# An attention and adapter block with shift and scale by condition: the order of transposes and value product inside PE's visits

**Trace summary.** How to read it: one execution, slowest core, us unless ns; L and a number is a source line. 1 busy time by engine, 2 the same in 40 slices (tenths; PEclk the granted TensorE clock), 3 DMA queues, 4 the chain that set the end, 5 groups by cost and what they waited for, 6 DMA issues and landing times. The chain is left out here.

```text
span 584.2 us, 12682 instructions
## 1 busy us (share of the span) xinstructions
PE 527.2 (90%) x4532; PEld 367.5 (63%) x4532; DVE 456.5 (78%) x1492; ACT 304.8 (52%) x607; POOL 175.8 (30%) x342
## 2 busy tenths in 40 slices
PE   1747899899999899999989999999999988999996
PEld 0436576566667567666657666744445677887884
DVE  4636978998988889988889888786654798779764
ACT  1521357676665766666667676564758032314040
POOL 2211022532222432323253222222564462233200
PEclk9997989999999999999999999986869999999999
DMA  6887081944846659368184684668955440404111
GB/s 214 298 109 106 10 107 25 176 64 71 115 65 80 82 122 118 60 82 108 39 102 74 78 112 69 82 81 230 293 173 173 71 168 20 151 13 145 17 72 73
DMA packets 47577, 62.08 MB, mean 106 GB/s; under 512 B 8249, under 2 KB 23929, under 8 KB 47515
## 3 DMA queue, kind: packets, MB, share of 16 engines
q1 hardware_dynamic: 47130, 60.22, 52.8%
q0 software_dynamic: 384, 1.05, 1.3%
HBM read 26.91 MB, written 8.66 MB: 61 GB/s over the span
## 5 line engine op out<-in xcount | busy, mean ns | idle before, releaser
L663 DVE CUSTOM_DVE_ANT_0 bank<-bank,tri 128x512 f32<-128x512 f32 (+3 forms) x512 | 241.0, 512 | 47.7 <-PE bank L391 43.7
L613 ACT ACTIVATE PR<-bank 128x512 f32<-128x512 f32 (+1 forms) x384 | 192.8, 528 | 75.1 <-PE bank L407 70.4
L777 POOL TENSOR_SCALAR_AFFINE_SELECT PR<-PR 128x256 f32<-128x256 f32 x256 | 97.6, 417 | 262.9 <-ACT PR L613 262.9
L391 PE MATMUL bank<-KS,QS 48*128 48x512 f32 (+3 forms) x512 | 143.8, 342 | 11.9 <-DMA KS<-KE 7.3
L407 PE MATMUL bank<-QS,KS 50*128 50x512 f32 (+3 forms) x512 | 139.6, 359 | 10.9 <-ACT PR L613 10.4
L468 PE MATMUL bank<-HT,WQ 64*128 64x512 f32 (+1 forms) x360 | 106.1, 400 | 4.0 <-POOL HT L1540 2.4
L391 PEld LDWEIGHTS bank<-KS,QS 48*128 48x128 f32 x512 | 89.0, 192 | 32.4 <-issue 15.3
L468 PE MATMUL bank<-HT,WK 64*128 64x512 f32 (+1 forms) x360 | 105.4, 400 | 0.5 <-DVE WK L1487 0.5
L407 PEld LDWEIGHTS bank<-QS,KS 50*128 50x128 f32 x512 | 82.9, 192 | 28.5 <-ACT PR L613 22.4
L447 PE MATMUL bank<-PR,V 128*17 128x512 f32 (+3 forms) x1024 | 87.6, 463 | 0.0
L663 DVE DVE_READ_ACCUMULATOR2_ANT MB<- 128x1 f32 x512 | 71.7, 140 | 0.0
(11 more groups left out here) (131 smaller groups left out, 542.1 us busy)
## 6 DMA issues: line engine op xcount, KB each, us to landing
QS<-QE SPq DMA_DIRECT2D x92, 128.0 KB, 4.7
KS<-KE SPq DMA_DIRECT2D x92, 128.0 KB, 6.9
ao_dram<-AO SPq DMA_DIRECT2D x16, 256.0 KB, 3.3
wm_late<-in_wmod SPq DMA_DIRECT2D x8, 512.0 KB, 6.0
AON<-ao_dram SPq DMA_DIRECT2D x4, 1024.0 KB, 9.4
X<-in_x SPq DMA_DIRECT2D x16, 256.0 KB, 6.8
out<-T SPq DMA_DIRECT2D x16, 256.0 KB, 2.0
XH<-in_x SPq DMA_DIRECT2D x3, 1024.0 KB, 6.6
```

The source lines that it names most:

```text
L391: mm = nc.tensor.matmul(MX[ring_bank[entry]][:, off:off + n], QS[rows(h, 48), f, j, qb * 128:(qb + 1) * 128], KS[rows(h, 48), f, j, 0:n], ...
L613: nc.scalar.activation(PR[:, gi, 2 * h + jj, FILL_OFF[s]:FILL_OFF[s] + n], ST[h][:, 0:n], ACT.Exp, scale=HD ** -0.5).then_inc(s_ex[h], 1)
L663: last = nc.vector.tensor_tensor_reduce(out=bank_[:, off:off + n], in0=bank_[:, off:off + n], in1=tri[:, L - n:L], scale=1.0, scalar=NEG, ...
L777: last = nc.gpsimd.affine_select(out=part, in_=part, compare_op=ALU.is_ge, fill=0.0, base=0, pattern=[[0, 2], [1, 128]], channel_multiplie ...
```

**Timings so far.**

- time before, median of 3 runs: 589.54 us (589.12 to 594.65)
- profiled execution, its own time: 585.93 us
- its span: 584.2 us, granted clock 0.956
- PE busy: 527.2 us (90%)
- PE weight load busy: 367.5 us (63%)
- DVE busy: 456.5 us (78%)
- ACT busy: 304.8 us (52%)
- GpSimd busy: 175.8 us (30%)
- max transposes (L430): 32, and L458's output transposes 128
- value product (L447): 1024 matmuls, 87.6 us busy

**Task.**

```python
# B, L, D, H = 4, 512, 512, 32 heads of 16; all float32
mod = (silu(c) @ wmod).reshape(4, 6, 1, -1)          # sa, ca, ga, sb, cb, gb
h = layernorm(x) * (1 + ca) + sa
q, k, v = (h @ W.T + b for the three weights), split in 32 heads
scores = einsum('bhqd,bhkd->bhqk', q, k) / sqrt(16)
att = softmax(where(causal, scores, -inf))
out = einsum('bhqk,bhkd->bhqd', att, v) @ Wo.T + bo
x = x + ga * out
h = layernorm(x) * (1 + cb) + sb
y = h @ W_base.T + b_base + alpha-weighted LoRA contributions of 4 experts
x = x + gb * y
```

**Modification.** In each of the four visits of a unit the transposes are issued ahead of the half value product that shares the visit. The waits stay attached to the calls: `pe_max_transpose` waits for the negated maxima and for the exponential that last read ST[1], `pe_out_transpose` for OE and for the DVE reader of its ring bank, `pe_pv` for the masks and for PO being copied. The other engines are unchanged.

```diff
@@ def pe_visit(pe, b, o, k, final, first):
+            if k == 1 and o >= 0:
+                pe_max_transpose(pe, b, 2 * o + 1)
             if k == 1 and not first:
                 pe_pv(pe, b, 2 * o - 1, PV_ORDER[:2])
+            if k == 7 and not final:
+                pe_max_transpose(pe, b, 2 * o + 2)
             if k == 7 and o >= 0:
                 pe_pv(pe, b, 2 * o, PV_ORDER[:2])
-            if k == 1 and o >= 0:
-                pe_max_transpose(pe, b, 2 * o + 1)
-            if k == 7 and not final:
-                pe_max_transpose(pe, b, 2 * o + 2)
             if k == 3 and not first:
+                pe_out_transpose(pe, b, 2 * o - 2)
                 pe_pv(pe, b, 2 * o - 1, PV_ORDER[2:])
-                pe_out_transpose(pe, b, 2 * o - 2)
+            if k == 9 and not first:
+                pe_out_transpose(pe, b, 2 * o - 1)
             if k == 9 and o >= 0:
                 pe_pv(pe, b, 2 * o, PV_ORDER[2:])
-            if k == 9 and not first:
-                pe_out_transpose(pe, b, 2 * o - 1)
```

**Estimate beforehand.** PE was taken to bound the kernel: 32 visits at 0.25 us add 8 us, less 1 to 2 us from DVE and a little absorbed by later waits, some 5 us net, giving 594.5 us, range 587.5 to 600.

**Effect.** Run time went up by 3.1%.

| | before | after |
|---|---|---|
| median of 6 runs each | 589.66 us (587.99 to 594.65) | 606.88 us (604.14 to 609.25) |
| ratio | | 1.031, 95% interval 1.0271 to 1.0348 |
| span of the profiled execution, granted clock | 584.2 us, 0.956 | 607.0 us, 0.943 |
| PE busy | 527.2 us (90%) | 535.3 us (88%) |
| DVE busy, ACT busy | 456.5, 304.8 us | 456.4, 304.1 us |

The kernel became 3.1% slower, 17 us in the medians. The work of DVE and ACT is the same to within 1 us. The two profiled executions lie 22.8 us apart, further than the medians: PE's idle time grew by 14.7 us between them, and its busy time by 8.1 us, as this one of before ran at a higher granted clock than this one of after. Over all runs the mean granted clock was 0.946 before (19 runs) and 0.950 after (6 runs).

A forecast was written before the change was run, and what follows sets the result against it.

The forecast's parts named there:

- The place and the mechanism of the loss: Slots 1 and 7: PE stops because the transpose writes the bank that head 1's exponential in the same slot reads.
- slots 3 and 9 would have none: Output transposes in slots 3 and 9: no new PE stop, as the ring bank is normally free by then.
- the size of the stop: Slots 1 and 7: a mean PE stop of 0.25 us, adding 8 us over 32 visits.
- how often PE stops: Slots 1 and 7: in some visits the exponential will be done, so PE does not stop there.
- when the bank comes free: Head 1's exponential ends near 321.75 in one visit, 203.60 in another; PE was free at 321.25 and came at 203.46.
- how the mean was taken: Slots 1 and 7: stops of some 0.5 us and 0.15 to 0.2 us read in two visits, mean set at 0.25 us.
- The credit for earlier output transposes: Slots 3 and 9: DVE gets them some 1.2 us earlier, gaining 1 to 2 us, bounded by PE's 2.1 us maxima waits.
- a little that later waits would absorb: After the new stops in slots 1 and 7: later waits take up a little of the added 8 us; no separate size.
- The way that the prediction gave to a faster kernel: Each visit: cheaper array turns plus DVE's earlier start save 0.1 us or more, about 583 us; over 1% faster: 0.1.

**Why the prediction was wrong.**

The main cause of the loss is a stop of PE at the transpose of the negated maxima in slots 1 and 7. It writes a score bank that ACT's exponential of the same slot is still reading. With the value product (1.27 us) in front, PE had useful work until the bank was free; with the transpose in front it stands still with that work queued behind it. PE's wait there grew from 0.3 to 15.0 us. The visits, PE's transpose and half value product at the end of these slots, grew from 1.56 to 2.14 to 2.29 us each at full clock, and together by 20.5 us between the two traces. The kernel took 606.9 us against 589.7. With the new order in these two slots alone it took 607.35 us; with it in slots 3 and 9 alone, 590.18 us.

- **The place and the mechanism of the loss were right.** The prediction named this stop, and that slots 3 and 9 would have none. Both hold.

- **The step that failed is the size of the stop: 0.25 us a visit as forecast, 0.6 to 0.7 us measured.** The sum was 32 visits at 0.25 us, 8 us. The visits grew by 0.58 to 0.73 us in most cases; 28 visits with a stop, at 0.6 us each, make 17 us, which is the difference of the medians (17.2 us). Three parts of that step were wrong: how often PE stops, when the bank comes free, and how the mean was taken.

- **How often.** The prediction said that in some visits the exponential would be done by then. PE waited at 29 of 32 transposes, among them 28 of the 30 that have a value product behind them. The reason stands in the trace of before: ACT's exponentials begin when their score matmuls end, so even an ACT with nothing else to do is not through in time.

A visit of slot 1 before the change, ACT and then PE:

```profile
310.19 0.60 ACT L613 ACTIVATE PR<-bank 128x512 f32<-128x512 f32 x1 [0.34 <-PE bank L407]
```

```profile
309.90 0.22 PE L407 MATMUL bank<-QS,KS 50*128 50x128 f32 x1
...
310.19 0.22 PE L407 MATMUL bank<-QS,KS 50*128 50x128 f32 x1
310.33 1.27 PE L447 MATMUL bank<-PR,V 128*17 128x512 f32 x16
311.54 0.28 PE L430 MATMUL bank<-ident,NM 128*32 128x128 f32 x1
311.75 0.39 PE L391 MATMUL bank<-KS,QS 48*128 48x256 f32 x1
```

ACT had idled 0.34 us, so it was not late. Head 1's score matmuls end at 310.12; its exponential starts at 310.19 and ends at 310.79, while PE was free for the visit at 310.33, 0.46 us earlier. The stop is built into the order of the slot: after head 1's score PE needs 0.2 us for the rest of the second head's parts, and ACT 0.6 us for the exponential.

- **When the bank comes free.** The prediction took half of a row of two merged exponentials (1.11 us) as the time of one. Each takes 0.60 to 0.62 us: in the visit of the changed kernel at 340 us one of 0.62 us is half of a merged row of 1.11 us, so the second begins before the first has ended. It also let the transpose start as soon as the exponential ends. In all 29 stops 0.14 us lie between that end and the start of the transpose; in the visit at 340 us they are 340.23 and 340.37, and all that PE starts between them is the transpose's weight load, at 340.34. The Trainium skill, in Perfetto Trace Analysis, section Per-engine timelines, states that an ACT instruction's reported end comes before its semaphore update has spread to all engines. The trace agrees: for 0.11 us after the end PE starts nothing.

- **How the mean was taken.** The prediction read 0.5 us and 0.15 to 0.2 us in two visits, both of slot 7 though one was called slot 1, and then set the mean at 0.25 us, nearer the smaller. The smaller came from a visit for which PE was late, after a stop of 1.5 us for ACT:

```profile
202.54 0.44 PE L407 MATMUL bank<-QS,KS 50*128 50x384 f32 x1 [1.49 <-ACT PR L613]
```

In the trace of before only 3 of the 30 visits are like it (0.21 or 0.22 us from PE's arrival to the end of the exponential), 2 at the half clock leave nothing, and the other 25 leave 0.41 to 0.60 us. With 0.14 us more in each of the 28, the trace of before gives an estimate of 16.5 us.

- **The credit for earlier output transposes, 1 to 2 us by way of DVE, did not show.** DVE's wait for the output transposes fell from 14.9 to 1.4 us, but PE's wait for the maxima, which was to shrink, did not (2.1 to 2.7 us). With the output transposes alone in front the kernel took 590.18 us, a ratio of 0.9992 (0.9951 to 1.0034). That interval is too wide to exclude 1 to 2 us, but PE's wait for the maxima was 2.5 us there too, and DVE waited longer for maximum parts instead (45.0 us against 30.9).

- **The prediction took off a little that later waits would absorb, and that did not come.** PE's wait for ACT at the score matmuls was 10.4 us before and 11.0 after, and 28 stops of some 0.6 us make up the whole difference.

- **The way that the prediction gave to a faster kernel, a saving of 0.1 us or more a visit from cheaper turns of the array between transposes and value product, is refuted in slots 3 and 9** (2.10 to 2.12 us in most visits, before and after). Where a turn was added, by putting the transpose between the two blocks of the value product, a visit grew by 0.13 us. That order took 592.31 us: the stop was gone although a transpose still stood ahead of value product matmuls. So what costs is the bank that isn't free, not the order as such.

- **A longer stop costs more.** With the changed kernel's order but the transpose waiting for the second exponential instead of the first, PE's wait was 31.0 us instead of 15.0 and the time 625.16 us instead of 606.88. The wait grew by 16.0 us and the time by 18.3 us, at a granted clock of 0.935 against 0.950.

- **The granted clock is not the cause.** It fell to 0.66 between 310 and 320 us of the changed kernel's trace, where the kernel before had 1.00; the fall came at 313 us, in a stop of 1.5 us at a score matmul. The kernel before has such a stop of 1.5 us too, up to 298.12 us, and its clock stayed at 1.00 there. The mean over the runs is 0.946 before and 0.950 after. The kernel with the transpose between the blocks had a profiled execution at 0.937 with a span of 593.8 us, the changed kernel one at 0.943 with 607.0 us. The two traces of before and after lie 22.8 us apart because PE's busy time grew by 8.1 us between them, at 0.956 and 0.943, besides 14.7 us of idle time; the medians lie 17 us apart.

The Trainium skill, in TensorE: Matmul & The Clock Gate, section The mechanism, calls matmuls a strict FIFO without reordering. The trace agrees: the value product, whose masks and bank were ready, started 0.24 us after the transpose at 340.37 and not during the 0.64 us of waiting.

**What to carry to other kernels.**

On the engine that bounds a kernel, put work that is ready between the instruction that gives another engine its input and the instruction that reuses the bank it reads; a wait of 0.3 us in the profile can be small only because something covers it. To size a stop before it exists, take from several visits the end of the reader, add the hand-over (here 0.14 us), and subtract the time at which the engine would now arrive; if the reader can't even start until that engine's own last instructions, the stop comes in every visit. Of the waits of ACT and DVE 34 us ended here, and more came back at other places (ACT's for score matmuls 70.4 to 118.5 us); where DVE's 14 us ended alone, no time was gained. The same change put 15 us of waiting on PE and cost 17.

**What the runs showed of the hardware that I had not expected.**

- At the half clock the stop can disappear: two visits of the changed kernel at 413 and 427 us took 2.82 and 2.83 us with no wait on ACT, like those of the kernel before at that clock (2.82 us). PE's last score matmuls take 0.30 us there instead of 0.22, and ACT's exponential 0.60 as before, so ACT was through when PE arrived. In three other visits at the half clock, at 112, 315 and 453 us, PE still waited 0.29, 0.24 and 0.68 us.
- A turn from value product to transpose and back costs 0.13 us where it is added by splitting the value product, but the order of the two in a visit of slots 3 and 9 makes no difference (2.10 to 2.12 us both ways).
- A stop costs PE a little more than its wait: in the visit at 340 us PE waited 0.64 us and the visit grew by 0.73 us. Without a stop the first value product matmul starts 0.15 us after the start of the last score matmul, before that ends (0.22 us).
- Executions of one kernel differ by up to 7 us with the granted clock: before, 593.0 us at 0.933 and 586.6 us at 0.956. Two single traces are too few to size an effect of 1%.
